# Two graph layers in one pipeline on one core: other diagonals, other head sums, other buffer counts, other orders

## The chip, the cores and the metric

The kernel runs on one core of a Trainium2 chip. The core has TensorE (PE, matrix products into PSUM, eight banks of 128 x 512 fp32), VectorE (DVE), ScalarE (ACT), GpSimd (POOL, SBUF only) and SyncE (SP), which here issues all DMAs. The metric is the device time of one execution, in microseconds. Input and output tensors lie in HBM.

## The reference

16 graphs of 512 nodes with 384 features. Two layers of a graph net with an adjacency in three parts, then a residual norm, then attention with 12 heads of 32 under the same adjacency, then a residual norm:

```python
adj_tri = jnp.triu(adj, k=1)
diag_mask = jnp.triu(adj, k=0) - adj_tri
for l in range(L):                       # 2 layers
    m_left = jnp.einsum('bsh,oh->bso', h, W_left[l])
    m_right = jnp.einsum('bsh,oh->bso', h, W_right[l])
    u_left = jnp.einsum('bih,bjh->bij', h, m_left) / temper
    u_right = jnp.einsum('bih,bjh->bij', h, m_right) / temper
    u = u_left * adj_tri + u_left * diag_mask + u_right * jnp.swapaxes(adj_tri, 1, 2)
    delta_exp_u = jnp.exp(u) * adj
    attention = delta_exp_u / (jnp.sum(delta_exp_u, axis=2, keepdims=True) + 1e-10)
    ctx = jnp.matmul(attention, jnp.einsum('bsh,oh->bso', h, W_lin[l]) + b_lin[l])
    h = jax.nn.relu(_layer_norm(ctx, ln_a[l], ln_b[l]))
...
scores = jnp.where(adj_e > 0, scores + beta * adj_e, -9000000000000000.0)
probs = jax.nn.softmax(scores, axis=-1)
out = jnp.einsum('bhqk,bhkd->bhqd', probs, v)
```

## The kernel before

Every operand of a product is held as a high and a low fp16 (or fp32r) part, and each product is three matmuls: high x high, high x low, low x high. So each result in PSUM is emptied twice: ScalarE writes the high part, VectorE the low part.

**Turns.** The program is a software pipeline over `TURNS` (-1 to 16). In turn n, layer 1 of graph n (stream B), layer 0 of graph n+1 (stream A), the projections (Q) and the attention of graph n-1 run side by side. Turns -1 and 0 have layers only, turn 15 (`drain`) one layer and attention, turn 16 (`last`) the rest of the attention alone.

**Orders.** Each engine runs its instructions strictly in the order of the program. `ORDERS` holds, for each engine and kind of turn, a string such as `F1 K2 B1`: take so many steps from that stream next. F is the first step of an attention unit (score product on TensorE, `masked_scores` on VectorE, `exp_scores` on ScalarE), K the later one (`pv`, `p_low`, `p_high`, and `turn_over` on SyncE), M the head sums, G TensorE's layer steps, S and G on SyncE the `put` and `get` of queries and keys. `order()` unrolls the strings. All that holds steps back is semaphores.

**Attention.** A unit is one head by 128 query rows; a graph has 48, in three groups of heads (m = 0, 1, 2) of 16 units. A unit takes a score bank `s % SCORES` (`SCORES = 4`): product (L765), mask and maximum (L1084), exp (L899), high part into `p_split[s % SPLITS]` (L906), low part (L1090), which frees the bank. Then SyncE issues a DMA transposition of `p_split` into `pT[s % TURNED]` (L610), and TensorE multiplies it with the values (L779, L781) into `heads_out`, one bank, four heads side by side, 66 columns each: two parts of 32 and the row sum. After four units `reduce` (L1099, L1101) adds the two parts and inverts the sums from PSUM, and GpSimd's `merge` (L1248, L1254) scales and adds them to the rows. `SPLITS = 3`, `TURNED = 4`.

**Stacks.** `get` fetches the queries and keys of a group of heads from `qk_dram` into `q_stack` and `k_stack`, which hold all 12 heads.

**Layers.** Results go through `BANKS = 3` work banks in turn (`FILL` numbers the fills). For a block of 128 rows j, step `u` makes the left product (columns 0 to (j+1) x 128) in one bank and the right product (columns j x 128 to 512) in the next. `exponents` on VectorE multiplies the left part before the diagonal with `edge` (L997), the diagonal of the left bank with `edge_diag` (L999), the right part with `edge` (L1002), and adds the diagonal (L1005). `edge_diag` and `edge` are cut by GpSimd's `select` (L1188, L1190). L823, L853 and L962 empty work banks too; `xb_lo` (L1067) is the low part of layer 1's input.

At the start the nine weights pass through `stage`, four slices laid over the two stacks.

## Time and profile before

| | us |
|---|---|
| three runs | 2215.21, 2216.48, 2219.09 (median 2216.48) |
| the profiled execution | 2214.64 |
| its span, first to last instruction | 2212.7 |

| engine | busy us | share of the span |
|---|---|---|
| PE | 1951.0 | 88% |
| DVE | 1871.9 | 85% |
| ACT | 1584.3 | 72% |
| POOL | 1158.3 | 52% |
| DMA (16 engines) | | 79% |

Busy time of an engine is the union of its instructions' records. Matmuls overlap, and so, a little, do neighbouring instructions of VectorE and ScalarE, so the sum of durations is more than the time taken. A wait `A <- B` is idle time of A's engine just before A, put down to B, which came last. The mean granted clock of TensorE over the span is 0.948 of 2.4 GHz.

### The profile page before, as it was taken

To read this page: it belongs to the slowest core of one execution; us is meant where nothing else is said; L and a number is where in the kernel's file an instruction comes from. 1 tells how busy PE (TensorE), PEld (TensorE's weight loads), DVE (VectorE), ACT (ScalarE), POOL (GpSimd) and SP (SyncE) were. 2 spreads that over 40 slices of the span, in tenths; PEclk is the share of its full clock that TensorE was granted. 3 is DMA by queue.
4 is the path that set the end of the run, shared out by engine and by line. 5 is a ranking of instruction groups with operands and counts; after the bars stand their busy time and mean duration, and the time that the engine had idled before them with its cause. 6 is when DMAs were issued, how large, how long until landed. Compare 5 with 4: busy or idle time off the path is not lost. (4 is left out here: it accounts for less than half of the span.)

```text
span 2212.7 us, 47657 instructions
## 1 busy us (share of the span) xinstructions
PE 1951.0 (88%) x16608; PEld 1247.1 (56%) x16608; DVE 1871.9 (85%) x4590; ACT 1584.3 (72%) x2842; POOL 1158.3 (52%) x1433
## 2 busy tenths in 40 slices
PE   6899899898989989898998989899898999989654
PEld 4566466565656656565665655556565555656332
DVE  4357989889898988989888898888989898988877
ACT  4347777877777787777768777686877777777665
POOL 4463555656455555645556465465646545554421
PEclk9899999999999999999999999999999999999665
DMA  5207898987878888787887888788887987977997
GB/s 192 65 21 167 142 183 170 179 179 153 184 144 190 173 178 182 147 184 148 181 178 160 186 148 192 146 184 173 164 186 154 187 155 173 174 161 156 176 180 146
DMA packets 942863, 361.80 MB, mean 164 GB/s; under 512 B 823968, under 2 KB 917920, under 8 KB 942624
## 3 DMA queue, kind: packets, MB, share of 16 engines
q1 hardware_dynamic: 942624, 358.77, 79.3%
q8 instruction: 131, 2.15, 0.4%
q14 instruction: 108, 0.88, 0.1%
HBM read 119.54 MB, written 37.75 MB: 71 GB/s over the span
## 5 line engine op out<-in xcount | busy, mean ns | idle before, releaser
L899 ACT ACTIVATE scores<-scores,neg_max 128x512 f32<-128x512 f32 x768 | 505.1, 667 | 230.2 <-DVE neg_max L1084 227.6
L1090 DVE SCALAR_TENSOR_TENSOR p_split<-scores,p_split 128x512 f16<-128x512 f32 x768 | 514.1, 680 | 78.5 <-ACT p_split L906 77.5
L1084 DVE CUSTOM_DVE_ANT_0 scores<-scores,bias 128x512 f32<-128x512 f32 x768 | 522.6, 697 | 46.1 <-PE scores L765 42.0
L906 ACT ACTIVATE p_split<-scores 128x512 f16<-128x512 f32 x768 | 452.8, 602 | 71.2 <-DMA pT<-p_split 68.0
L765 PE MATMUL scores<-k_stack,q_stack 96*128 96x512 f16 x768 | 278.0, 401 | 133.6 <-DVE p_split L1090 132.3
L779 PE MATMUL heads_out<-v_sb,pT 128*128 128x66 f16 x3072 | 265.4, 195 | 44.8 <-DMA pT<-p_split 30.1
L779 PEld LDWEIGHTS heads_out<-v_sb,pT 128*128 128x128 f16 x3072 | 222.3, 100 | 107.9 <-DMA pT<-p_split 42.0
L781 PE MATMUL heads_out<-v_sb,pT 128*128 128x34 f16 x3072 | 254.9, 182 | 0.0
L781 PEld LDWEIGHTS heads_out<-v_sb,pT 128*128 128x128 f16 x3072 | 206.1, 98 | 50.5 <-issue 6.0
L1248 POOL TENSOR_TENSOR heads<-heads,inv_sum 128x128 f32<-128x128 f32 x192 | 77.0, 401 | 275.9 <-DVE inv_sum L1101 275.8
L1220 POOL TENSOR_TENSOR erow<-erow,adjT_sb 128x512 f32<-128x512 f32 x128 | 163.7, 1279 | 70.4 <-ACT erow L840 70.4
L713 PE MATMUL work<-hl_hi,e_hi 128*128 128x386 f32 x512 | 186.9, 365 | 11.0 <-POOL e_lo L1210 10.9
L765 PEld LDWEIGHTS scores<-k_stack,q_stack 96*128 96x128 f16 x768 | 69.7, 98 | 210.2 <-DVE p_split L1090 162.2
L1215 POOL TENSOR_TENSOR hl_lo<-lin_rows,hl_hi 128x384 fp32r<-128x384 f32 x128 | 119.4, 933 | 127.0 <-ACT hl_hi L835 125.3
L1210 POOL TENSOR_TENSOR e_lo<-erow,e_hi 128x512 fp32r<-128x512 f32 x96 | 122.8, 1279 | 104.2 <-ACT e_hi L845 103.0
L962 DVE TENSOR_TENSOR hw_lo<-work,hw_hi 128x512 f16<-128x512 f32 x192 | 130.0, 684 | 55.3 <-ACT hw_hi L823 53.3
L714 PE MATMUL work<-hl_lo,e_hi 128*128 128x384 f32 x512 | 174.1, 340 | 0.0
L715 PE MATMUL work<-hl_hi,e_lo 128*128 128x386 f32 x512 | 174.0, 340 | 0.0
L823 ACT CAST hw_hi<-work 128x512 f16<-128x512 f32 x192 | 112.2, 585 | 62.1 <-PE work L650 61.0
L1205 POOL TENSOR_TENSOR bias<-bias,masked 128x512 f32<-128x512 f32 x64 | 81.3, 1271 | 125.0 <-ACT bias L910 125.0
L650 PE MATMUL work<-xb_hi,w_hi 128*128 128x512 f16 x288 | 110.5, 384 | 24.9 <-DVE xb_lo L1067 24.9
L1199 POOL TENSOR_SCALAR masked<-bias 128x512 f32<-128x512 f32 x64 | 123.4, 1929 | 9.6 <-DMA bias<-in_adj 4.3
(126 smaller groups left out, 5606.6 us busy)
## 6 DMA issues: line engine op xcount, KB each, us to landing
qk_dram<-qk_split SPq DMA_DIRECT2D x96, 256.0 KB, 2.8
q_stack<-qk_dram SPq DMA_DIRECT2D x144, 128.0 KB, 2.8
k_stack<-qk_dram SPq DMA_DIRECT2D x144, 128.0 KB, 3.1
adjT_sb<-in_adjT SPq DMA_DIRECT2D x64, 256.0 KB, 3.0
bias<-in_adj SPq DMA_DIRECT2D x64, 256.0 KB, 3.2
xT_stage<-in_xT SPq DMA_DIRECT2D x48, 256.0 KB, 3.6
rows<-in_x SPq DMA_DIRECT2D x16, 768.0 KB, 5.0
pT<-p_split SPq DMA_TRANSPOSE x768, 3.3
```

The source lines that it names most:

```text
L713: nc.tensor.matmul(work[b][:, 0:FEAT + 2], e_hi[:, j, cols], hl_hi[:, j, :], start=(j == 0), stop=False)
L714: nc.tensor.matmul(work[b][:, 0:FEAT], e_hi[:, j, cols], hl_lo[:, j, :], start=False, stop=False)
L715: last = nc.tensor.matmul(work[b][:, 0:FEAT + 2], e_lo[:, j, cols], hl_hi[:, j, :], start=False, stop=(j == NB - 1))
L765: nc.tensor.matmul(scores[s % SCORES][:, :], q_stack[0:3 * HD, h, i * P:(i + 1) * P], k_stack[0:3 * HD, h, :], start=True, stop=True).then ...
L779: nc.tensor.matmul(heads_out[:, cols], pT[:, s % TURNED, j, :], v_sb[:, j, h, :], start=(j == 0), stop=False)
L781: last = nc.tensor.matmul(heads_out[:, high], pT[:, s % TURNED, NB + j, :], v_sb[:, j, h, HD:], start=False, stop=(j == NB - 1))
L899: nc.scalar.activation(scores[s % SCORES][:, :], scores[s % SCORES][:, :], ACT.Exp, bias=neg_max[:, s % UNITS:s % UNITS + 1], scale=-1.0). ...
L906: nc.scalar.mul(p_split[:, s % SPLITS, 0, :], scores[s % SCORES][:, :], P_SCALE).then_inc(p_hi_done, 1)
L962: nc.vector.tensor_sub(hw_lo[:, side, m, :], work[b][:, :], hw_hi[:, side, m, :]).then_inc(emptied[b], 1)
L1084: nc.vector.tensor_tensor_reduce(out=scores[s % SCORES][:, :], in0=scores[s % SCORES][:, :], in1=bias[:, i, :], scale=-1.0 / SCORE_SCALE, ...
L1090: nc.vector.scalar_tensor_tensor(out=p_split[:, s % SPLITS, 1, :], in0=scores[s % SCORES][:, :], scalar=P_SCALE, in1=p_split[:, s % SPLITS ...
L1220: nc.gpsimd.tensor_mul(erow[:, r % E_ROWS, :], erow[:, r % E_ROWS, :], adjT_sb[:, j, :]).then_inc(e_done, 1)
```

## The change

1. `u` fills two work banks as before, but differently: fill `D` has the left product of the diagonal block alone (128 columns), fill `u` the left product before the diagonal and the right product from the diagonal on, in one bank. VectorE copies the diagonal's entries on or below the diagonal from the first bank into the second by a predicated copy with the constant mask `below`, and then makes one product of 512 columns with `edge`. `select` on GpSimd adds the two parts of `edge`'s diagonal block (`upper`).
2. The head sums: ScalarE copies 264 columns of `heads_out` to `sums` in SBUF, VectorE inverts the row sums there, GpSimd adds the two parts (`merge`). `pv` of the next group waits for the ScalarE copy (`summed`).
3. `q_stack` and `k_stack` hold two groups of heads (8 heads) in place of three; `get` of group t waits for the score products of group t-2.
4. `SPLITS` 3 to 6, `TURNED` 4 to 5, `SCORES` 4 to 3, `BANKS` 3 to 4. `stage` lies over `p_split` and `pT`; the first `p_high` and `turn_over` wait for the last weight.
5. All tables of `ORDERS` are new.

```diff
-BANKS = 3
-SCORES = 4
-SPLITS, TURNED = 3, 4
+BANKS = 4
+SCORES = 3
+SPLITS, TURNED = 6, 5
+STACKS = 2
...
     SCALAR: {
...
         'last': (
-            "Q1 P1 K1 F1 K2 Q1 F3 P1 K1 F1 K1 Q1 K1 F3 K2 F1 K1 F2 K2 F1 K1 F1 K2 F1 K2 F3 K1 F1 K2 F2 K1 F1 "
...
+            "Q1 K1 M1 K1 F1 K1 F2 K1 Q1 K1 F1 K1 F1 K1 M1 F1 K1 F1 P1 K1 F1 K1 P1 F2 K1 F1 K1 M1 K1 F1 K1 F2 "
...
-        q_stack = sb("q_stack", [P, HEADS, NODES], F16)
-        k_stack = sb("k_stack", [P, HEADS, NODES], F16)
+        q_stack = sb("q_stack", [P, STACKS * GROUP, NODES], F16)
+        k_stack = sb("k_stack", [P, STACKS * GROUP, NODES], F16)
...
             def get(a, m, side):
...
-                sp.wait_ge(put_done[side], 16 * (KB * a + m + 1))
-                if a:
-                    sp.wait_ge(qk_done, UNITS * (a - 1) + PER_GROUP * (m + 1))
+                t = KB * a + m
+                sp.wait_ge(put_done[side], 16 * (t + 1))
+                need(sp, qk_done, PER_GROUP * (t - STACKS + 1))
...
             def u(g, l, j):
...
+                bank_free(diag)
+                product(LEFT, work[d][:, 0:P], nodes).then_inc(work_ready, 1)
+                bank_free(f)
+                if j:
+                    product(LEFT, work[b][:, 0:j * P], slice(0, j * P))
+                product(RIGHT, work[b][:, j * P:], slice(j * P, NODES)).then_inc(work_ready, 1)
...
             def pv(s):
...
-                    need(pe, reduced, s // GROUP)
+                    need(pe, summed, s // GROUP)
...
+            def sums_of_heads(r):
+
+                act.wait_ge(pv_done, GROUP * (r + 1))
+                need(act, merged, r - 1)
+                nc.scalar.copy(sums[:, r % 2, :, :].rearrange("p h c -> p (h c)"),
+                               heads_out[:, 0:GROUP * V_COLS]).then_inc(summed, 1)
...
+            def diagonal(g, l, j):
...
+                wait_fill(dve, ("u", g, l, j))
+                nc.vector.copy_predicated(work[b][:, j * P:(j + 1) * P], below[:, :].bitcast(I32),
+                                          work[d][:, 0:P]).then_inc(emptied[d], 1)
...
             def exponents(g, l, j):
...
+                wait_emptied(dve, ("D", g, l, j))
+                nc.vector.scalar_tensor_tensor(out=erow[:, r % E_ROWS, :], in0=work[b][:, :], scalar=1.0 / (W_SCALE * TEMPER),
+                                               in1=edge[:, j, :], op0=ALU.mult, op1=ALU.mult).then_inc(emptied[b], 1)
...
-            def reduce(r):
...
+            def invert(r):
...
+                dve.wait_ge(summed, r + 1)
                 need(dve, merged, r - 1)
...
+                nc.vector.reciprocal(inv_sum[:, r % 2, :], sums[:, r % 2, :, 2 * HD]).then_inc(inverted, 1)
...
             def select(g, j):
...
+                pool.wait_ge(diag_cut, g * NB + j + 1)
+                nc.gpsimd.tensor_add(edge[:, j, cols], edge[:, j, cols], upper[:, :]).then_inc(selected, 1)
...
             def merge(r):
...
-                pool.wait_ge(reduced, r + 1)
+                pool.wait_ge(summed, r + 1)
+                nc.gpsimd.tensor_add(heads[:, r % 2, :, :], sums[:, r % 2, :, 0:HD], sums[:, r % 2, :, HD:2 * HD]).then_inc(heads_added, 1)
```

**Place 1: VectorE, turn 4, block j = 2 of stream A.** The numbers behind `work` and `scores` are banks; `ISA` with `scores` is `masked_scores`. Before:

```order
L1099 TENSOR_REDUCE heads<-heads_out 128x128
L1101 RECIPROCAL inv_sum<-heads_out 128x4
L1090 SCALAR_TENSOR_TENSOR p_split<-scores2,p_split 128x512
L1084 ISA scores1,neg_max<-scores1,bias 128x512
L1084 ISA neg_max 128x1
L997 SCALAR_TENSOR_TENSOR erow<-work2,edge 128x256
L999 SCALAR_TENSOR_TENSOR diag_part<-work2,edge_diag 128x128
L1002 SCALAR_TENSOR_TENSOR erow<-work0,edge 128x256
L1005 TENSOR_TENSOR erow<-erow,diag_part 128x128
```

The same block in the changed program (line numbers are its own, as in all its rows):

```order
L1130 SCALAR_TENSOR_TENSOR p_split<-scores2,p_split 128x512
L1130 SCALAR_TENSOR_TENSOR p_split<-scores0,p_split 128x512
L1124 ISA scores2,neg_max<-scores2,bias 128x512
L1124 ISA neg_max 128x1
L1052 TENSOR_TENSOR e_lo<-erow,e_hi 128x512
L1124 ISA scores0,neg_max<-scores0,bias 128x512
L1124 ISA neg_max 128x1
L1033 COPY_PREDICATED work1<-below,work0 128x128
L1045 SCALAR_TENSOR_TENSOR erow<-work1,edge 128x512
L1130 SCALAR_TENSOR_TENSOR p_split<-scores1,p_split 128x512
```

Four instructions of the block have become two, and the reduction is gone. `masked_scores` on bank 2 now stands one instruction behind the `p_low` that frees this bank.

**Place 2: ScalarE, last turn, from unit 729 on.** L899 and L906 are `exp_scores` and `p_high`. Before:

```order
L906 ACTIVATE p_split<-scores1 128x512
L899 ACTIVATE scores0<-scores0,neg_max 128x512
L906 ACTIVATE p_split<-scores2 128x512
L906 ACTIVATE p_split<-scores3 128x512
L899 ACTIVATE scores1<-scores1,neg_max 128x512
L906 ACTIVATE p_split<-scores0 128x512
L906 ACTIVATE p_split<-scores1 128x512
L899 ACTIVATE scores2<-scores2,neg_max 128x512
```

In the changed program L933 is `exp_scores`, L942 `p_high`, L948 the copy of the head sums:

```order
L942 ACTIVATE p_split<-scores0 128x512
L948 COPY sums<-heads_out 128x264
L942 ACTIVATE p_split<-scores1 128x512
L933 ACTIVATE scores2<-scores2,neg_max 128x512
L942 ACTIVATE p_split<-scores2 128x512
L933 ACTIVATE scores0<-scores0,neg_max 128x512
L933 ACTIVATE scores1<-scores1,neg_max 128x512
L928 CAST v_sb<-work3 128x4x4x32
L942 ACTIVATE p_split<-scores0 128x512
L942 ACTIVATE p_split<-scores1 128x512
L948 COPY sums<-heads_out 128x264
```

Three banks follow each other in place of four, and every fourth unit the copy stands among them; the copy belongs to a group whose last `p_high` lies some units back.

## Rows read from the trace of the kernel before

**Rows 1.** Stretches: us; PE, PEld, DVE, ACT, POOL busy (instructions); clock; DMA; GB/s

```profile
0.00:176.00 176.00, 142.82 (x797) 88.08 (x798) 83.36 (x164) 77.63 (x128) 83.95 (x91) 0.94 0.32 102
176.00:1997.00 1821.00, 1671.88 (x14506) 1077.43 (x14505) 1615.08 (x3999) 1369.98 (x2478) 1003.46 (x1239) 0.98 0.84 170
1997.00:2113.00 116.00, 87.27 (x811) 55.10 (x809) 98.16 (x243) 79.40 (x141) 50.50 (x63) 0.82 0.87 167
2113.00:2212.70 99.70, 49.05 (x498) 26.48 (x498) 75.27 (x188) 57.31 (x98) 20.43 (x42) 0.55 0.82 158
...
1086.00:1217.00 131.00, 119.93 (x1037) 76.86 (x1035) 115.25 (x287) 97.49 (x177) 72.19 (x89) 0.97 0.83 167
```

**Rows 2.** The instructions on `p_split`: count, min/median/max ns, first and last start

```profile
L906 ACT ACTIVATE p_split<-scores x768: 572/598/737, 176.2 to 2201.7; 128x512 f16<-128x512 f32 x192
...
L610 SPq DMA_TRANSPOSE pT<-p_split x768: 1231/1238/2687, 177.7 to 2203.0; - x192
...
DMA to landing us min/median/max: 3.0/3.3/5.8
```

**Rows 3.** Waits in 1086 to 1217 us: in total, times, longest us

```profile
PE scores L765 <- DVE p_split L1090: 6.5, 7, 2.1
...
PE work L650 <- DVE xb_lo L1067: 1.8, 2, 1.3
...
ACT p_split L906 <- DMA pT<-p_split: 1.6, 3, 0.9
```

**Rows 4.** Waits in the last turn, 2113 to 2212.7 us

```profile
PE scores L765 <- DVE p_split L1090: 23.8, 29, 2.5
...
ACT p_split L906 <- DMA pT<-p_split: 19.1, 25, 1.8
```

**Rows 5.** Timeline of VectorE, last turn: start us, us

```profile
2135.49 0.70 DVE L1084 CUSTOM_DVE_ANT_0 scores<-scores,bias 128x512 f32<-128x512 f32 x1 [0.80 <-issue]
2136.11 0.14 DVE L1084 DVE_READ_ACCUMULATOR2_ANT neg_max<- 128x1 f32 x1
2136.11 0.68 DVE L1090 SCALAR_TENSOR_TENSOR p_split<-scores,p_split 128x512 f16<-128x512 f32 x1
```

**Rows 6.** Groups by line, 1086 to 1217 us: busy us, mean ns, idle before

```profile
L1099 DVE TENSOR_REDUCE heads<-heads_out 128x128 f32<-128x256 f32 x12 | 5.0, 416 | 0.2 <-PE heads_out L781 0.2
...
L1002 DVE SCALAR_TENSOR_TENSOR erow<-work,edge 128x512 f32<-128x512 f32 (+3 forms) x8 | 3.9, 483 | 1.7 <-PE work L650 1.7
...
L1005 DVE TENSOR_TENSOR erow<-erow,diag_part 128x128 f32<-128x128 f32 x8 | 3.4, 423 | 0.3
...
L997 DVE SCALAR_TENSOR_TENSOR erow<-work,edge 128x128 f32<-128x128 f32 (+2 forms) x6 | 2.5, 412 | 0.0
...
L999 DVE SCALAR_TENSOR_TENSOR diag_part<-work,edge_diag 128x128 f32<-128x128 f32 x8 | 2.2, 279 | 0.0
```

**Rows 7.** VectorE by shape, whole run; and the instructions of L1005

```profile
L1002 DVE SCALAR_TENSOR_TENSOR erow<-work,edge 128x512 f32<-128x512 f32 x32 | 21.9, 686 | 14.5 <-PE work L650 14.5
...
L1005 DVE TENSOR_TENSOR erow<-erow,diag_part x128: 291/292/1342, 31.5 to 2025.8; 128x128 f32<-128x128 f32 x128
```

**Rows 8.** Groups by line, whole run

```profile
L1248 POOL TENSOR_TENSOR heads<-heads,inv_sum 128x128 f32<-128x128 f32 x192 | 77.0, 401 | 275.9 <-DVE inv_sum L1101 275.8
...
L853 ACT COPY nat<-work 128x386 f32<-128x386 f32 x128 | 63.3, 494 | 63.9 <-PE work L715 62.7
```

**Rows 9.** Timeline of TensorE, full turn: start us, us

```profile
1097.46 0.38 PE L765 MATMUL scores<-k_stack,q_stack 96*128 96x512 f16 x1
1097.67 0.22 PE L650 MATMUL work<-hw_hi,xb_hi 128*128 128x128 f16 x1
1097.73 0.22 PE L650 MATMUL work<-hw_lo,xb_hi 128*128 128x128 f16 x1
```

**Rows 10.** Groups by line, whole run, ScalarE

```profile
L899 ACT ACTIVATE scores<-scores,neg_max 128x512 f32<-128x512 f32 x768 | 505.1, 667 | 230.2 <-DVE neg_max L1084 227.6
```

More of the change, by code:

```diff
@@ L13 @@
 F16 = mybir.dt.float16
+I32 = mybir.dt.int32
 P = 128
@@ L115, in biases, with with_diagonals @@
     return [("bias",) + divmod(b, NB) for b in range(NB * n - lag, NB * (n + 1) - lag) if 0 <= b < NB * GRAPHS]
+def with_diagonals(steps):
+    for step in steps:
+        if step[0] == "u":
+            yield ("D",) + step[1:]
+        yield step
 def layer_chain(g, l, engine):
@@ L124, in layer_chain @@
     steps = []
-    for step in layer_fills(g, l):
+    for step in with_diagonals(layer_fills(g, l)) if engine == VECTOR else layer_fills(g, l):
         steps.append(step)
@@ L159, in streams @@
         return {"H": weights, "X": x, "A": a, "B": b, "Q": proj, "P": biases(n, 2),
[L160 removed]
+                "F": named(("exp",), units(n, 0)), "K": named(("hi",), units(n, SPLIT_LAG)),
+                "M": named(("sums",), merges(n))}
     if engine == VECTOR:
         return {"H": weights, "A": a, "B": b, "Q": proj, "F": named(("max",), units(n, 0)),
[L163 removed]
+                "K": named(("lo",), units(n, SPLIT_LAG)), "M": named(("invert",), merges(n)),
                 "N": named(("moments3", "finish"), rows_after(n))}
@@ L175, in streams @@
     puts += [("put", one, m, side) for m in (0, 1) for side in (LEFT, RIGHT)] if exists(one) else []
-    gets = [("get",) + put[1:] for put in puts]
+    gets = [("get", late, m, side) for m in (1, 2) for side in (LEFT, RIGHT)] if exists(late) else []
+    gets += [("get", one, 0, side) for side in (LEFT, RIGHT)] if exists(one) else []
     if n < 0:
@@ L391, in graph_layers @@
         edge = sb("edge", [P, NB, NODES], F32)
-        edge_diag = sb("edge_diag", [P, NB, P], F32)
-        diag_part = sb("diag_part", [P, P], F32)
+        upper = sb("upper", [P, P], F32)
+        below = sb("below", [P, P], F32)
         erow = sb("erow", [P, E_ROWS, NODES], F32)
@@ L419, in graph_layers @@
         pT = sb("pT", [P, TURNED, 2 * NB, P], F16)
+        sums = sb("sums", [P, 2, GROUP, V_COLS], F32)
         heads = sb("heads", [P, 2, GROUP, HD], F32)
@@ L484, in graph_layers @@
         put_done = [sem("q_put"), sem("k_put")]
-        stacked = [[sem(f"{side}_stacked{m}") for m in range(KB)] for side in "qk"]
+        stacked = [[sem(f"{side}_stacked{i}") for i in range(STACKS)] for side in "qk"]
         qk_done = sem("qk_done")
@@ L527, in e_lo_of_row @@
                 eng.wait_ge(e_lo_done, per * (NB - 1) + j)
-        stage = [q_stack[:, :, :].rearrange("p a b -> p (a b)")[:, i * 2 * KB * FEAT:(i + 1) * 2 * KB * FEAT].bitcast(F32)
-                 for i in (0, 1)]
-        stage += [k_stack[:, :, :].rearrange("p a b -> p (a b)")[:, i * 2 * KB * FEAT:(i + 1) * 2 * KB * FEAT].bitcast(F32)
-                  for i in (0, 1)]
+        spare = [p_split[:, :, :, :].rearrange("p s e n -> p (s e n)"), pT[:, :, :, :].rearrange("p s b n -> p (s b n)")]
+        stage = [spare[i // 2][:, i % 2 * 2 * KB * FEAT:(i % 2 + 1) * 2 * KB * FEAT].bitcast(F32) for i in range(4)]
         w_dram = [wl[0], wr[0], wlinT[0], wl[1], wr[1], wlinT[1], wq, wk, wv]
@@ L953, in _ @@
                         p_high(*at)
+                    elif kind == "sums":
+                        sums_of_heads(*at)
         @block.vector
@@ L996, in exponents @@
-                if j:
-                    nc.vector.scalar_tensor_tensor(out=erow[:, e, 0:j * P], in0=work[left][:, 0:j * P], scalar=c,
-                                                   in1=edge[:, j, 0:j * P], op0=ALU.mult, op1=ALU.mult)
-                nc.vector.scalar_tensor_tensor(out=diag_part[:, :], in0=work[left][:, j * P:(j + 1) * P], scalar=c,
-                                               in1=edge_diag[:, j, :], op0=ALU.mult, op1=ALU.mult).then_inc(emptied[left], 1)
-                wait_fill(dve, step, 1)
@@ L1002, in exponents @@
-                nc.vector.scalar_tensor_tensor(out=erow[:, e, j * P:], in0=work[right][:, j * P:], scalar=c,
-                                               in1=edge[:, j, j * P:], op0=ALU.mult, op1=ALU.mult).then_inc(emptied[right], 1)
-                wait_emptied(dve, step, 1)
-                nc.vector.tensor_add(erow[:, e, j * P:(j + 1) * P], erow[:, e, j * P:(j + 1) * P],
-                                     diag_part[:, :]).then_inc(z_done, 1)
+                wait_emptied(dve, ("D", g, l, j))
@@ L1140, in _ @@
                         lin(*at)
+                    elif kind == "D":
+                        diagonal(*at)
                     elif kind == "u":
```

126 lines of the change are left out of this document (69 added, 57 removed), and 71 rows, old and new, of the table ORDERS.

## The prediction

> **What bounds the kernel now.** I first read how long a turn lasts and what each engine does in it. The 14 full turns, in which attention of one graph runs beside a layer of each of the two next graphs, take 1821 us together, 130.1 us each; before them lie 176 us with layers only, after them a drain turn of 116 us and a last turn of 99.7 us with attention alone [rows 1]. The cuts are at every 48th `p_high`, the first of which starts at 176.2 us [rows 2]. In the full turn that I took as the sample (131 us) TensorE is busy 119.9 us, VectorE 115.3, ScalarE 97.5, GpSimd 72.2 [rows 1]. Next, who waits: of TensorE's idle 11 us, 6.5 us are spent in front of a score product until `p_low` (L1090) has emptied a score bank, seven times, and 1.8 us in front of a `W` product until VectorE has written `xb_lo` [rows 3]. Nearly all that TensorE lacks comes from VectorE being late. So neither is the bound alone: TensorE is close to full, and most of its holes are made by VectorE, which is nearly full too. ScalarE and GpSimd have 33 and 59 us to spare.
>
> The last turn is another regime. TensorE has the lower clock there (0.55 granted, so mostly 1.2 GHz) and is busy half the time, VectorE 75 of 99.7 us [rows 1]. ScalarE waits 25 times, 19.1 us, in front of `p_high` for the landing of a transposition, and TensorE 29 times, 23.8 us, for a score bank [rows 4]. The first is the origin: `p_split` has three buffers, and `p_high(s)` writes the one that transposition s-3 reads. `p_high` 0.60 us, `p_low` 0.68, issue to landing 3.3 [rows 2, 5]: about 4.7 us with the hand-overs, 1.56 us a unit with three buffers; measured between the first and last `p_high` of this turn it is (2201.7 - 2113) / 47 = 1.89 us [rows 1, 2].
>
> **The change, part by part (full turn).** *Diagonals.* A turn has eight rows of scores of the layers. Today VectorE does the left part (L997, six times), the diagonal (L999), the right part (L1002) and an addition (L1005): 2.5 + 2.2 + 3.9 + 3.4 = 12.0 us [rows 6]. In their place come eight products over 512 columns, 0.686 us each by the one full-width form of L1002 [rows 7], 5.5 us, and eight predicated copies of 128x128. No row shows a predicated copy. The nearest below is L999, one operand in PSUM and one in SBUF, 128x128, 0.279 us; the nearest above is L1005, 0.423 us on average [rows 6]. That is 2.2 to 3.4 us. L1005 has a median of 0.292 us and a maximum of 1.342 [rows 7]: most are as short as L999, some are held up. I take 0.28 us, since the copy has one SBUF and one PSUM operand like L999, hence 2.2 us. The Trainium skill ("SBUF — State Buffer", Who interferes with whom) says that a VectorE instruction with two SBUF inputs contends with a GpSimd instruction that reads SBUF, and one with a single SBUF input does not. The spread of L1005 agrees with it. By that rule the copy is safe at the low price, but the additions that the change gives GpSimd would hold up what VectorE still does with two SBUF inputs; the sum doesn't use it.
>
> *Head sums.* The reduction L1099, 5.0 us a turn, leaves VectorE [rows 6]. The reciprocal stays. VectorE's records fall by 17.0 and grow by 7.7 us (8.9 at the upper end): 9.3 us less. But a record overlaps the next: `max` starts at 2135.49, lasts 0.70, and `p_low` starts at 2136.11 [rows 5], 0.08 us earlier than its end. With 26 records fewer (42 go, 16 come) 2.1 us of that was never time. So VectorE gets **7 us** free a turn (6 at the other end). ScalarE gets 12 copies of 264 columns from PSUM. L853 copies 386 columns in 0.494 us [rows 8]; scaled by columns 0.34, not scaled 0.49; I take 0.41, as part of it is fixed: 4.9 us (4.1 to 5.9). ScalarE goes from 97.5 to 102.4 us: hidden, as it has 33 us idle, but `p_high` and `exp` stand behind a copy that waits for the fourth `pv` of a group, and `pv` of the next group waits for that copy. The order puts the copy some units later than the last high part of its group (place 2), so I cost the wait at nothing; without that cover it would be up to 0.5 us twelve times. GpSimd gets 12 additions of 128x128 and four for the diagonal of `edge`, by L1248 0.40 us each [rows 8], 6.4 us on 72.2: hidden in its idle time, except at the very end, where the last merge gets longer by 0.5 us.
>
> *TensorE.* For j = 1 to 3 the left product is cut in two, 27 matmuls more a layer, 54 a turn, with the same columns. The 128-column matmuls start 0.06 us apart, and one follows a matmul of 512 columns after 0.21 [rows 9]: the cost goes by columns, so the cut costs nothing, and at most the rounding of these rows, 54 x 0.01 = 0.5 us. I take 0.
>
> *Banks.* Score banks go from four to three, banks of the layers from three to four. A score bank is held from the product to the end of `p_low`. Even without any queueing that is 0.38 + 0.70 + 0.14 + 0.67 + 0.60 + 0.68 us and some hand-overs [rows 2, 5, 9, 10], 3.3 to 3.6 us. With three banks a unit can't be faster than 1.2 us; a full turn has 2.71. What can be lost is slack: VectorE used to have a bank to itself for up to 4 x 2.71 = 10.8 us, now 8.1. The order has been drawn up anew: place 1 shows `max` on bank 2 with one instruction (0.6 us) between it and the `p_low` that frees this bank, which just covers the product on TensorE (0.38 us).
>
> *p_split six, pT five.* In full turns ScalarE hardly waits for landings; 1.6 us a turn at most go [rows 3]. At the start these two buffers take the weights in the stacks' stead, so the first `p_high` and the first transposition wait for the last weight; at 176 us it is long split. *Stacks for two groups.* `get` of group t now waits for the score products of group t-2, and the transpositions are queued behind it on SyncE. In the order it stands some transpositions into group t-1, when those are long done, and at least three transpositions ahead of the first product of group t. Cost 0; were it late, each transposition behind it would be, and TensorE's next group.
>
> **From 7 us on VectorE to the turn.** It can't give much more than TensorE's waits for VectorE, 6.5 + 1.8 = 8.3 us [rows 3]; it can give nothing, if the waits stay where they are. VectorE itself has 15.7 us idle in the sample turn [rows 1], so not every us off it is one off the turn. I take 4.5 us, two thirds of the 7: 14 x 4.5 = **63 us**.
>
> **Drain turn.** One layer instead of two, 12 groups: VectorE loses 2.2 + 5.0 us of records, less overlap (19 x 0.08) 5.7; TensorE is only 75% busy. I take 8 us, as landings are waited for here too. **Last turn.** The loop over three split buffers goes. Next come: SyncE's issue of a transposition, 1.24 us [rows 2]; VectorE, 0.62 + 0.6 us; three score banks, 1.2 us. Three limits so close will not all be reached; I take 1.5 us a unit: 47 x (1.89 - 1.5) = 18 us (8 to 27), the longer merge included. **Start.** 176 us, layers alone, a fourth bank: 2 us (0 to 5). Sum: 63 + 8 + 18 + 2 = 91 us. The profiled execution took 2214.6 us (span 2212.7), the median of the runs is 2216.5: forecast 2216.5 - 91 = **2125 us**.
>
> **Rivals.**
> *R1, all of it arrives.* VectorE's lateness vanishes: 8.3 us a turn, drain 12, last turn 22, start 4: 116 + 12 + 22 + 4 = 154 us, 2062 us. For it: the waits on VectorE are nearly all that TensorE waits for. Against: ScalarE at 102 of 122 us would then make new ones.
> *R2, full turns don't move.* TensorE's waits move to other places (`exp` behind the new copies, work banks) and VectorE only idles more. Only the ends gain: 18 + 8 + 2 = 28 us, 2188 us. For it: VectorE already idles 15.7 us a turn beside a TensorE that waits for it.
> *R3, slower: the three score banks bind.* If queueing keeps the mean hold of a bank above three units of the forecast turn, 3 x 2.62 = 7.9 us, the unit follows the hold. Today the hold may be anything up to 10.8 us, and the seven waits a turn say that at times it is all of it. At 8.4 us a unit takes 2.8, a turn 134.4, 4.3 us more: 60 - 28 = 32 us slower, 2248 us. For it: the cover of one instruction in place 1. Against: 3.6 of 7.9 us are work.
> *R4:* new waits for the head sums or the stacks cancel the gain: around 2215.
>
> **How the numbers follow.** Forecast 0.55, with a range of its own of 2085 to 2165 (3 to 6.5 us a turn, last turn 8 to 27). R1 0.12, R2 0.15, R3 0.15, R4 0.03. The range 2050 to 2240 leaves out a third of R1 and half of R3, 0.12. A measurement of this kernel can tell some 0.2% from no change. Faster: 0.55 + 0.12 + 0.15 less a little for R2 = 0.81; same 0.03; slower 0.16.
>
> **What would show it.** In the profile of the changed kernel: full turns of 125 to 126 us; VectorE busy 106 to 107 us in each, ScalarE 102, GpSimd 79; predicated copies of 0.28 us; copies of sums of 0.41 us; TensorE's wait for a score bank under 6.5 us a turn; in the last turn no wait of `p_high` for a landing, and a unit of 1.5 us. The forecast is wrong if TensorE's wait for `p_low` grows (R3), if VectorE has its 7 us less and the turn stays at 130 us (R2), or if waits for `sums` or for the stacks stand among TensorE's first.

## The result: 2032.5 us, below the predicted range

| | before | after |
|---|---|---|
| runs, median (lowest to highest), us | 2216.48 (2215.21 to 2219.09) | 2032.54 (2032.47 to 2033.76) |
| span of the profiled execution, us | 2212.7 | 2032.0 |
| ratio, 95% interval | | 0.9174 (0.9156 to 0.9192) |

The gain is 184 us; 91 were forecast, and the range ended at 2050. Both profiles are cut at every 48th `p_high`, as in the prediction:

| | before | after | gain | forecast gain |
|---|---|---|---|---|
| start | 176.2 | 174.4 | 1.8 | 2 |
| 14 full turns | 1820.7 (130.05 each) | 1652.7 (118.05 each) | 168.0 | 63 |
| drain turn | 116.0 | 113.0 | 3.0 | 8 |
| last turn | 99.8 | 91.9 | 7.9 | 18 |

So the full turns gave 105 us more than forecast, and both ends gave less. The same stretches in the view by windows (us; PE, PEld, DVE, ACT, POOL busy; clock; DMA share; GB/s), to be laid beside [rows 1]; the last row is one full turn:

```profile
0.00:174.00 174.00, 139.95 (x870) 91.28 (x871) 77.64 (x140) 76.00 (x126) 85.63 (x99) 0.93 0.30 96
174.00:1827.00 1653.00, 1605.97 (x15266) 1091.81 (x15265) 1514.13 (x3634) 1408.86 (x2643) 1111.53 (x1461) 1.00 0.94 187
1827.00:1940.00 113.00, 91.32 (x837) 59.07 (x836) 92.53 (x226) 83.29 (x155) 57.81 (x77) 0.82 0.84 170
1940.00:2032.00 92.00, 47.63 (x504) 26.57 (x501) 72.28 (x177) 62.19 (x113) 26.23 (x55) 0.55 1.00 182
1001.00:1119.00 118.00, 114.94 (x1095) 78.07 (x1093) 108.27 (x261) 100.91 (x190) 79.66 (x106) 1.00 0.95 188
```

VectorE has 7.0 us less in a turn (115.25 to 108.27), just what was worked out; ScalarE's 100.9 and GpSimd's 79.7 are close to the 102 and 79 forecast. But the turn is 12.0 us shorter, not 4.5. The prices of the new operations, by line in that turn (busy us, mean ns, idle before):

```profile
L1290 POOL TENSOR_TENSOR heads<-sums 128x128 f32<-128x128 f32 x12 | 5.5, 460 | 1.7 <-ACT sums L948 1.6
L1045 DVE SCALAR_TENSOR_TENSOR erow<-work,edge 128x512 f32<-128x512 f32 x8 | 5.5, 684 | 0.3
...
L948 ACT COPY sums<-heads_out 128x264 f32<-128x264 f32 x12 | 4.8, 396 | 0.6 <-PE heads_out L815 0.6
...
L1033 DVE COPY_PREDICATED work<-below,work 128x128 f32<-128x128 int32 x8 | 2.4, 298 | 0.1
```

The predicated copy takes 0.298 us (0.28 taken), the copy of the sums 0.396 (0.41 taken). Waits in the same turn (in total, times, longest us):

```profile
ACT scores L933 <- DVE neg_max L1124: 10.0, 11, 1.7
...
DVE p_split L1130 <- ACT p_split L942: 3.4, 4, 1.5
...
PE work L675 <- DVE xb_lo L1107: 1.1, 3, 0.5
...
PE work L675 <- DVE xc_lo L1107: 1.0, 2, 0.7
...
PE scores L799 <- DVE p_split L1130: 0.9, 1, 0.9
```

TensorE's wait for a score bank is 0.9 us where it was 6.5 [rows 3]. In the last turn:

```profile
PE scores L799 <- DVE p_split L1130: 27.4, 27, 2.7
...
ACT sums L948 <- PE heads_out L815: 8.8, 5, 4.4
...
PE heads_out L813 <- DMA pT<-p_split: 7.9, 11, 1.5
...
PEld heads_out L813 <- ACT sums L948: 6.4, 7, 1.8
```

(PEld is TensorE's loading of weights.) `p_high` hardly waits for landings there any more: twice, 0.8 us in all, where it was 25 times and 19.1 us [rows 4]. Yet TensorE waits even longer than before for a score bank, 27.4 us for 23.8. Issue and landing of the transpositions, over the whole run (min/median/max):

```profile
L635 SPq DMA_TRANSPOSE pT<-p_split x768: 1231/1276/2833, 176.7 to 2021.8; - x192
...
DMA to landing us min/median/max: 3.0/3.5/8.0
```

**What "busy" hid.** In the timeline of TensorE after (start us, us) products of 512 columns are recorded 0.38 us long but start 0.22 apart:

```profile
1009.68 0.38 PE L675 MATMUL work<-xb_lo,w_hi 128*128 128x512 f16 x1
1009.90 0.38 PE L675 MATMUL work<-xb_hi,w_lo 128*128 128x512 f16 x1
1010.12 0.38 PE L799 MATMUL scores<-k_stack,q_stack 96*128 96x512 f16 x1
1010.34 0.19 PE L813 MATMUL heads_out<-v_sb,pT 128*128 128x66 f16 x1
```

So up to 0.16 us in front of a late product still counts as busy. I therefore took, for each shape, the 30th percentile of the interval from its start to the next start as its price, and call what is above the **stretch**, put down to the product that started late. For the 14 full turns, us a turn:

| | before | after |
|---|---|---|
| all products at their price | 112.3 | 112.4 |
| stretch | 17.8 | 5.7 |
| of it before score products | 7.4 | 1.3 |
| before `pv` | 2.6 | 1.2 |
| before `W` with `xb`, `xc` (first of each) | 2.5 | 2.4 |
| before transpositions of `nat` | 1.7 | 0.0 |
| before the u products with `xa` (three) | 1.9 | 0.0 |
| before `hl_lo x e_hi` | 0.8 | 1.5 |

TensorE does the same 112 us of work in both. Before, the view by windows showed 11 us idle in the sample turn; the stretch was 17.8. Part of that is the clock: granted 0.98 over the full turns before [rows 1] and 1.00 after, about 0.02 x 130 = 2.6 us a turn at most.

### The profile page after: what moved, and what is told of

Same layout as the page of the kernel before. It is cut to its first block, busy times and chain, and to the rows that moved or that the text cites. A ratio compares the mean times of both kernels' runs of the same rounds, so it can differ in the third digit from the quotient of the medians.

```text
span 2032.0 us, 49801 instructions
## 1 busy us (share of the span) xinstructions
PE 1884.9 (93%) x17472; PEld 1268.7 (62%) x17472; DVE 1756.6 (86%) x4174; ACT 1630.3 (80%) x3034; POOL 1281.2 (63%) x1691
## 4 chain that ended last, share of the span: by engine, by line
PE 63%; DVE 15%; POOL 6%; issue 5%; ACT 5%; DMA 4%; SPq 0%; DVEq 0%; POOLq 0%; ACTq 0%
PE work L675 37%; PE scores L799 6%; PE work L746 5%; PE work L748 4%; PE work L747 4%; PE heads_out L813 4%; DVE scores L1124 4%; DVE p_split L1130 4%; DMA pT<-p_split 3%; DVE rows L1086 2%; PE heads_out L815 2%; DVE hw_lo L1007 1%; POOL nat L1273 1%; POOL nat L1271 1%; PE work L761 1%
## 5 line engine op out<-in xcount | busy, mean ns | idle before, releaser
L933 ACT ACTIVATE scores<-scores,neg_max 128x512 f32<-128x512 f32 x768 | 516.1, 677 | 172.6 <-DVE neg_max L1124 171.6
L1124 DVE CUSTOM_DVE_ANT_0 scores<-scores,bias 128x512 f32<-128x512 f32 x768 | 529.0, 695 | 70.0 <-PE scores L799 56.0
L942 ACT ACTIVATE p_split<-scores 128x512 f16<-128x512 f32 x768 | 458.8, 608 | 8.6 <-DMA pT<-p_split 0.8
L799 PE MATMUL scores<-k_stack,q_stack 96*128 96x512 f16 x768 | 298.0, 397 | 60.7 <-DVE p_split L1130 56.9
L813 PE MATMUL heads_out<-v_sb,pT 128*128 128x66 f16 x3072 | 257.0, 194 | 23.0 <-DMA pT<-p_split 18.2
L813 PEld LDWEIGHTS heads_out<-v_sb,pT 128*128 128x128 f16 x3072 | 218.2, 99 | 61.1 <-DMA pT<-p_split 22.4
L815 PE MATMUL heads_out<-v_sb,pT 128*128 128x34 f16 x3072 | 247.4, 182 | 0.0
L815 PEld LDWEIGHTS heads_out<-v_sb,pT 128*128 128x128 f16 x3072 | 202.4, 98 | 52.5 <-issue 7.9
L746 PE MATMUL work<-hl_hi,e_hi 128*128 128x386 f32 x512 | 198.3, 387 | 12.1 <-POOL e_lo L1252 11.9
L799 PEld LDWEIGHTS scores<-k_stack,q_stack 96*128 96x128 f16 x768 | 76.0, 99 | 123.0 <-DVE p_split L1130 60.4
L1266 POOL TENSOR_TENSOR deviation<-var_floor,half 128x4 f32<-128x4 f32 x32 | 33.0, 1030 | 176.8 <-DVE var_floor L1066 176.8
L675 PE MATMUL work<-hw_lo,xa_hi 128*128 128x128 f16 (+3 forms) x528 | 128.0, 263 | 0.0
```

Source lines behind the costliest of these rows:

```text
L675: last = nc.tensor.matmul(dst, a(k), b(k), start=(k == 0 and j == 0), stop=(k == KB - 1 and j == 2))
L746: nc.tensor.matmul(work[b][:, 0:FEAT + 2], e_hi[:, j, cols], hl_hi[:, j, :], start=(j == 0), stop=False)
L799: nc.tensor.matmul(scores[s % SCORES][:, :], q_stack[0:3 * HD, slot, i * P:(i + 1) * P], k_stack[0:3 * HD, slot, :], start=True, stop=True ...
L813: nc.tensor.matmul(heads_out[:, cols], pT[:, s % TURNED, j, :], v_sb[:, j, h, :], start=(j == 0), stop=False)
L815: last = nc.tensor.matmul(heads_out[:, high], pT[:, s % TURNED, NB + j, :], v_sb[:, j, h, HD:], start=False, stop=(j == NB - 1))
L933: nc.scalar.activation(scores[s % SCORES][:, :], scores[s % SCORES][:, :], ACT.Exp, bias=neg_max[:, s % UNITS:s % UNITS + 1], scale=-1.0). ...
```

## The experiments

Each number is the median; the interval is that of the ratio to the kernel before. "Turn" is the mean of the 14 full turns in the profile. "Rows" of an order, old or new, are its strings in `ORDERS`. The theories for the 7.5 us a turn that were not forecast (12.0 less 4.5) are: **A**, VectorE's relief is worth more than I took; **B**, the new order; **C**, the split and transposed buffers; **D**, the fourth layer bank.

**1. VectorE's relief alone, in the old order.** `b_low384`, and `b_low256` with 256 for 384:

```diff
-  nc.vector.scalar_tensor_tensor(out=p_split[:, s % SPLITS, 1, :], in0=scores[s % SCORES][:, :], ...
+  nc.vector.scalar_tensor_tensor(out=p_split[:, s % SPLITS, 1, 0:384], in0=scores[s % SCORES][:, 0:384], ...
```

> The kernel before, old order and old buffers, with only VectorE's load cut: p_low works on 384 of its 512 columns (the low part of the last 128 keys of each unit is zero instead, so that part of the computation is left out). At 0.13 us for 128 columns of p_low, 48 a turn, VectorE loses about 6.4 us a full turn, nearly the 7 us that the change frees. Theory A (TensorE's real floor is 113 us a turn, and VectorE's lateness alone holds the turn at 130): the turn falls by more than VectorE loses or by about as much, 7 to 12 us, and the time is 2050 to 2115 us, with the dips of TensorE's clock fewer. Theory B (the new order and the extra buffers gave the gain beyond 4.5 us): the turn falls by at most two thirds of 6.4, 4.3 us, time 2150 to 2200 us. Theory C (the six split buffers): full turns fall by under 3 us here, time above 2170 us. The last turn should change by under 5 us in all theories, since landings bind there.

> The kernel before with p_low on 256 of 512 columns (the low parts of the last 256 keys left out), 12.8 us less on VectorE a full turn; with 6.4 us less the turn fell by 3.2. If VectorE's load holds the old turn: another 3 us or more a turn, under 2130 us. If the old order holds it (Theory B): the second 6.4 us bring half of the first or less, 2145 to 2173 us.

Measured: 2173.4 us (0.9804, 0.9789 to 0.9818), turn 127.4; and 2161.2 (0.9748, 0.9731 to 0.9764), turn 127.0. The views by windows of one turn of each:

```profile
1076.00:1203.00 127.00, 118.37 (x1044) 76.92 (x1041) 110.57 (x288) 98.54 (x179) 71.97 (x89) 0.99 0.85 175
```

```profile
1067.00:1194.00 127.00, 118.37 (x1041) 76.63 (x1040) 105.74 (x287) 98.28 (x178) 71.85 (x89) 0.99 0.84 174
```

VectorE's records fall by 4.7 and 9.5 us (less than the 6.4 and 12.8 expected), the turn by 2.7 and 3.1. The second step brings 0.4 us a turn: the old order gives hardly more than 3 us for VectorE. The stretch before score products falls only from 7.4 to 5.6 and 4.7 us. As a share, 2.7 / 4.7 = 0.57 is close to the two thirds that I had taken. Theory A falls; B and C both stand.

**2. The new kernel with the old load on VectorE.** `a_oldload`, its core, shortened:

```diff
-  nc.vector.copy_predicated(work[b][:, j * P:(j + 1) * P], below[:, :].bitcast(I32), work[d][:, 0:P])
-  nc.vector.scalar_tensor_tensor(out=erow[:, r % E_ROWS, :], in0=work[b][:, :], ...
+  (the left part, the diagonal, the right part and the addition as in the kernel before)
+  nc.vector.tensor_reduce(idle_heads[:, :, :], sums[:, r % 2, :, 0:2 * HD]..., op=ALU.add)
```

> The kernel after, new order, banks and buffers, with VectorE's load put back: the diagonals by four VectorE operations as before, and beside the new head sums a reduction of the old shape whose result nobody reads, at the place of the reciprocal (nothing of the result is left out). VectorE does about 17 us of records a turn more and 7.7 less, as before; ScalarE's copies and GpSimd's additions stay. Theory A (VectorE's relief is the gain): full turns go back to 125 to 130 us, time 2130 to 2200 us, and TensorE waits again for p_low. Theory B or C (order and buffers carry the gain beyond 4.5 us a turn): the turn is at most 4.5 to 5 us longer than 118, time 2095 to 2105 us at most.

Measured: 2087.3 us (0.9414, 0.9400 to 0.9428), turn 121.4. One turn by windows, and its waits:

```profile
1024.00:1146.00 122.00, 116.24 (x1043) 75.86 (x1042) 115.58 (x289) 101.43 (x191) 78.63 (x101) 1.00 0.92 182
```

```profile
PE scores L793 <- DVE p_split L1129: 2.5, 4, 1.1
...
PE work L755 <- DVE diag_part L1038: 1.1, 1, 1.1
```

VectorE is as busy as in the kernel before (115.6 against 115.3), and the turn is still 8.7 us shorter than 130.05. So **129 of the 184 us** need none of VectorE's relief; the relief gives the other 55, by the spans 46 of them in full turns (3.3 each) and 4 in the drain turn. My expectation for theory B or C, at most 2105 us, holds.

`a_oldload` keeps more of the change than rows, buffers and banks: the copy of the head sums on ScalarE, GpSimd's additions and the stacks for two groups. The copy can account for a small part of the 8.7 us. In the kernel before, the first `pv` of a group of four waits until VectorE has read `heads_out`; in its sample turn:

```profile
PE heads_out L779 <- DVE inv_sum L1101: 0.8, 1, 0.8
```

Over its full turns this makes 1.1 us of the stretch a turn; in `a_oldload` it is gone. The clock (1.00 for 0.98) is in the 8.7 us too.

**3. Banks.** `a_banks34`:

```diff
-BANKS = 4
-SCORES = 3
+BANKS = 3
+SCORES = 4
```

> The kernel after with three banks for the layers and four for the scores, the split of the kernel before, in the new order (drawn up for 4 and 3). Theory D (the fourth layer bank carries part of the gain): turns longer by 3 us or more and the 174 us of start longer by 5 to 15, time above 2080 us; TensorE waits for layer banks. Theory A: VectorE empties banks early enough, time within 15 us of 2033, and the fourth score bank gives nothing in full turns, perhaps 2 to 6 us in the last turn, if the three score banks bind there (1.71 us a unit).

Measured: 2104.1 us (0.9493, 0.9479 to 0.9507), turn 122.8, 4.8 more. The stretch moves from the score products (0.1 us a turn) to the layers' (4.0 before the u products, 1.3 before `ident x rows`); the last turn takes 89.7, 2.2 less than with three. So in this order a fourth layer bank in place of a fourth score bank is worth 4.8 us a turn, and the score banks bind in the last turn by 2 us. The start is 2.4 us longer, not 5 to 15.

**4. Buffers, in the new order.** `a_wait3` sets both limits, `a_hi3` and `a_hi4` only the first (3 or 4), `a_tr4` only the second:

```diff
-  if s >= SPLITS:
-      wait_turned(act, s - SPLITS)
+  if s >= 3:
+      wait_turned(act, s - (3 if s < 700 else SPLITS))
...
-  need(sp, pv_done, s - TURNED + 1)
+  need(sp, pv_done, s - (4 if s < 700 else TURNED) + 1)
```

> The kernel after, in which up to unit 699 (all full turns and most of the drain) p_high waits for the transposition three units back and a transposition for the pv four units back, as with three split and four transposed buffers; from unit 700 on as in the kernel after. Theory C (the six and five buffers carry part of the gain in full turns): turns longer by 3 us or more, time above 2075 us, with ScalarE waiting for landings again. Theory A or B: landings are no limit in full turns (1.6 us a turn in the kernel before), so the turn grows by 0 to 1.5 us, time 2033 to 2055 us.

> The kernel after, in which up to unit 699 only p_high waits as with three split buffers (for the landing of the transposition three units back); transposed buffers stay five. In the kernel after 44% of the high parts of full turns start before the transposition three units back has landed (issue plus 3.4 us). Theory C1 (of the 22 us a turn that the run with both limits lost, the split buffers carry nearly all): 2300 to 2345 us. Theory C2 (the transposed buffers carry half or more): 2150 to 2200 us.

> The same with four in place of three split buffers up to unit 699. In the kernel after 7% of the high parts start before the landing four units back, by 4.7 us a turn in all. If each such wait reaches TensorE: 2033 + 14 x 4.7 = 2099 us; if the slack behind takes half of it, 2050 to 2070 us. If the count of buffers alone (and not how many the order needs at once) mattered, it would lie midway to the run with three, above 2150 us.

> The kernel after, in which up to unit 699 only the transposition waits as with four transposed buffers (for the pv four units back). Theory C1: within 15 us of 2033 us, 2030 to 2048. Theory C2: 2150 us or more, with transpositions queued on SyncE behind one that waits for pv.

| | time, us | ratio, interval | turn | above 118.05 |
|---|---|---|---|---|
| `a_wait3` | 2341.5 | 1.056 (1.0536 to 1.0583) | 139.8 | 21.8 |
| `a_hi3` | 2248.2 | 1.0125 (1.0102 to 1.0148) | 134.1 | 16.1 |
| `a_hi4` | 2077.7 | 0.9365 (0.9346 to 0.9384) | 121.5 | 3.5 |
| `a_tr4` | 2059.5 | 0.9287 (0.9263 to 0.9310) | 119.9 | 1.9 |

With the buffer limits of the kernel before, the kernel after is 125 us slower than the kernel before. One turn of `a_hi3` by windows, and its waits:

```profile
1117.00:1254.00 137.00, 120.42 (x1095) 79.41 (x1094) 108.99 (x262) 100.90 (x190) 80.04 (x105) 0.96 0.81 162
```

```profile
ACT p_split L942 <- DMA pT<-p_split: 21.0, 11, 5.0
PE scores L799 <- DVE p_split L1130: 8.4, 5, 4.5
```

`p_high` waits for landings, behind it stand `p_low` and the score bank, and TensorE waits for these. VectorE's load is untouched (109.0 us), yet the page names VectorE as the one that TensorE waits for: just the sign by which I had read the kernel before. `a_hi3` came out under its expectation (2300 to 2345): both limits together cost more than their sum, 309 us over the kernel after against 216 + 27 by the medians. Its profiled execution took 2264.6 us, 16 above its median, so 16.1 is some 1 us a turn too much. `a_hi4` lies between its two expectations: 3.5 of the 4.7 us a turn arrive. `a_tr4` is 12 us above the end that I gave.

**5. Buffers, in the old order.** `b_split64`:

```diff
-SPLITS, TURNED = 3, 4
+SPLITS, TURNED = 6, 4
```

> The kernel before, old order, with six split buffers instead of three (transposed buffers stay four). In its full turns only 2% of the high parts start before the landing three units back, since the order keeps them apart. Theory B (the order has to make use of the buffers): full turns fall by under 1 us, only the last turn gains, where ScalarE waits 19 us for landings: 8 to 20 us, so 2190 to 2210 us. Theory C (the buffers by themselves decouple): full turns fall by 3 us or more, 2150 us or less.

Measured: 2210.2 us (0.9971, 0.9957 to 0.9985), turn 129.5, last turn 99.8. Six split buffers alone give 6 us, and these in full turns: the last turn didn't move, against all that I expected. Its waits there:

```profile
PE scores L765 <- DVE p_split L1090: 23.0, 27, 2.5
PE heads_out L779 <- DMA pT<-p_split: 18.3, 23, 2.0
```

ScalarE's 19.1 us for landings are gone, and TensorE's `pv` waits 18.3 us for the same landings instead. The difference between 4 and 5 can be counted in the traces. How many transpositions are under way (issued less than 3.4 us ago, or not yet issued) when a `p_high` of a full turn starts:

| share of the high parts with at least | 3 under way | 4 | 5 |
|---|---|---|---|
| before | 2% | 0 | 0 |
| `b_split64` | 3% | 0 | 0 |
| after | 44% | 7% | 2% |

The old rows keep high parts so far apart that three buffers do, and further buffers go all but unused. The new rows need four to five.

**6. Is it that high parts come early?** Of the high parts of full turns 60% stand behind one to three later units' `exp` on ScalarE in the old rows, 10% behind one in the new ones, and a score bank is held 9.5 us on average before and 6.2 after. `b_prompt6` rewrites only the places of the high parts on ScalarE and of the low parts on VectorE, with six split buffers, `b_prompt3` with three. ScalarE's row for a full turn, its start:

```diff
-  "P1 K1 B1 F1 K1 B1 K1 F1 B1 F2 B2 P1 K1 B1 K1 B1 F1 ...
+  "P1 K1 B1 K1 F1 B1 K1 F1 B1 K1 F1 K1 F1 B2 P1 B2 K1 F1 ...
```

> The kernel before with six split buffers, and in its full turns and the drain turn ScalarE's row rewritten so that every high part stands ahead of the next unit's exp (before, 60% of them stand behind one to three later exps; in the kernel after 10% behind one), and VectorE's row so that a low part stands behind at most one later max (before, 58% behind two or three). Nothing else is moved: VectorE's load, banks and TensorE's row are those of before. Theory B1 (the old order kept high parts late, as three buffers force it to, and that held score banks 9.5 us and stretched TensorE): turns fall by 4 to 9 us and the hold of a bank to under 7.5 us, time 2080 to 2150 us. Theory B2 (the gain of the new order is in where the layers' work stands, or in their fourth bank): turns within 1 us, 2195 to 2225 us.

> The same rewritten rows with the three split buffers of the kernel before. Theory B1: early high parts then wait for landings, as in the kernel after with three (+13 to +16 us a turn there), and ScalarE's wait for landings grows from 1.6 us a turn to over 10: slower than before, 2250 us or more. If the buffers do not matter for it: as the run with six, within 10 us.

Measured: 2262.2 us (1.0199, 1.0180 to 1.0218), turn 133.1; and 2370.9 (1.0688, 1.0665 to 1.0712), turn 139.9. Theory B1 falls in its first half: early high and low parts alone shorten the hold only from 9.4 to 8.4 us and cost 3.6 us a turn against `b_split64`. Here the stretch before `pv` (3.2 us), the u products with `xa_hi` (2.8) and `nat` (2.6) grows: what now stands behind the steps that were moved forward comes late. At least three transpositions are under way at 17% of the high parts of `b_prompt6`, against 44% after. B1's second half holds: three for six buffers costs 6.8 us a turn in these rows, where it cost 0.6 in the old ones. ScalarE's wait for landings is 6.7 us in one turn of `b_prompt3`, not the 10 that I expected. Theory B2, turns within 1 us, falls too.

**7. What holds the kernel after.** `a_low256` is the edit of experiment 1 with 256 columns in the kernel after. `a_half` moves only the high half of a transposition, from the sixth unit on:

```diff
-  sp.dma_start_transpose(out=pT[:, s % TURNED, :, :], in_=p_split[:, s % SPLITS, :, :].rearrange("p e k -> p (e k)"))
+  sp.dma_start_transpose(out=pT[:, s % TURNED, 0:NB, :], in_=p_split[:, s % SPLITS, 0, :])
```

> The kernel after with p_low on 256 of 512 columns, 12.8 us less on VectorE a full turn. TensorE's products started one behind the other fill 113 us of the 118. If what is left of TensorE's waits is VectorE's: turns of 114 to 116 us, 1975 to 2010 us. If not (floor reached, rest is hand-overs): within 10 us of 2033 us.

> The kernel after in which each transposition past the fifth moves only the high half of its split buffer, 512 of 1024 columns (the low halves that TensorE reads are those of the first five units, so that part of the computation is left out). In the last turn of the kernel after the DMA engines' busy share is 1.00 and a unit takes 1.71 us where 1.5 were predicted; in its full turns the share is 0.95. If the DMA engines set the last turn: a unit of 1.5 us or less there, the turn 10 us shorter or more, time under 2022 us. If VectorE and the order set it: the last turn falls by under 3 us. If landings also hold full turns, these fall by more than 1 us each, and the time is under 2010 us.

`a_low256`: 2010.6 us (0.9061, 0.9042 to 0.9080), turn 116.8, less of a gain than the 114 to 116 us that one theory gave, more than the other's. One turn by windows:

```profile
1000.00:1117.00 117.00, 115.01 (x1096) 78.06 (x1095) 97.26 (x263) 100.43 (x190) 79.32 (x105) 1.00 0.96 191
```

The stretch before score products goes to 0.1 us, the rest (4.4) stays: 11 us less on VectorE (97.3 for 108.3) brings 1.2 us a turn.

`a_half`: 2025.5 us (0.9152, 0.9139 to 0.9166). Full turn and last turn by windows:

```profile
1001.00:1118.00 117.00, 113.98 (x1090) 77.65 (x1089) 107.73 (x259) 99.92 (x189) 79.73 (x105) 1.00 0.58 136
```

```profile
1936.00:2025.00 89.00, 47.13 (x505) 26.60 (x503) 72.20 (x177) 62.34 (x113) 26.47 (x56) 0.55 0.58 115
```

The DMA engines' busy share falls from 0.95 and 1.00 to 0.58 and the median landing from 3.5 to 2.5 us, but the turn only by 0.2 us and the last turn by 2.3 (91.4 in the repeat below, 89.1 here). The bytes moved don't set the full turn, nor most of what the last turn takes beyond the forecast.

**8. More buffers still.** `SPLITS, TURNED = 6, 6` (`a_s66`), `5, 6` (`a_s56`), and the kernel after once more.

> The kernel after with six transposed buffers instead of five (split buffers stay six). Four instead of five cost 27 us. If each further buffer still decouples SyncE's queue from TensorE's pv: 2015 to 2028 us. If five were enough for this order: 2029 to 2036 us.

> The kernel after with five split buffers and six transposed ones, the same memory in all. In full turns of the kernel after 1.8% of the high parts start before the landing five units back, by 0.1 us a turn in all, so five should do there; in the last turn 23% do. Expected: full turns as with six, the last turn up to 5 us longer, 2025 to 2042 us.

> The kernel after once more, on the chip of the three runs beside it, so that a few us can be told apart: 2030 to 2036 us.

Measured: 2032.1 us (0.9182, 0.9169 to 0.9196), 2031.9 (0.9179, 0.9165 to 0.9193) and 2030.9 (0.9178, 0.9162 to 0.9193). The same within 0.1%: six and five are enough for these rows, and five and six do as well. No version that computes everything beat the kernel after.

## Why the prediction was wrong

**The step that failed** is "From 7 us on VectorE to the turn". It priced the full turn by VectorE's relief alone: "It can't give much more than TensorE's waits for VectorE, 6.5 + 1.8 = 8.3 us", and put everything else in the diff at nothing. Two things were wrong in it.

*The ceiling.* 8.3 us were idle time as the page shows it, after the modelled end of the last matmul. From start to start, TensorE's products fill 112.3 of 130.05 us. The right ceiling was 17.8 us, and 12.0 of it came. Even R1, "all of it arrives", stopped at 2062 us. The Trainium skill ("Perfetto Trace Analysis", Identifying the Most-Contended Engine) says that the busy share of matmuls is no good measure of how near the roofline a kernel is, because they are pipelined. The trace agrees: 92% busy before (119.9 of 131 us) with 86% of the time priced (112.3 of 130.05), and I had not weighed it. The Trainium skill gives as its reason there that pipelined products look smaller in the trace. Here they look larger, recorded 0.38 us long and started 0.22 apart.

*The cause.* That `p_low` comes last before a score product was taken to mean that VectorE is nearly full. With VectorE's load unchanged, the rest of the change, the new rows with their buffers and banks above all, already brings the turn to 121.4 us (experiment 2); up to 1.1 us of that can be the copy of the head sums. This term, 8.7 us a turn or 122 in all, stood in the sum as zero. The relief, forecast at 4.5 us a turn, measured 3.3 on top of it (46 for 63 us), and 2.7 in the old rows for two thirds of it (experiment 1): that term was a little high.

**The buffers.** "In full turns ScalarE hardly waits for landings; 1.6 us a turn at most go" is true of the old rows (experiment 5: 0.6 us a turn), and no price of the buffers in the new ones: some 15 to 16 us a turn for split buffers beyond three, 1.9 for the fifth transposed one. The missing wait showed that the old order gets by with three buffers, not what more of them are worth in another order. The Trainium skill ("Perfetto Trace Analysis", Optimization Strategy) says that the same gap coming back on an engine that should be saturated can mean too few buffers; the seven waits a turn for a score bank [rows 3] were such gaps, but experiment 5 shows that more buffers don't close them without other rows. The same goes for the fourth layer bank, which I put at nothing in full turns: taken back for a score bank, it costs 4.8 us.

**What isn't settled.** Rows, buffers and banks were drawn up together, and each was tried alone against the others' old or new state, so their prices don't add. New rows with few buffers lose, more buffers in old rows give 6 us, and early high parts in old rows lose. What in the new rows uses the buffers so well, beyond the earlier high parts, was not isolated: the rows of all five engines differ, and I tried one feature of them. The old rows with four layer banks and three score banks, and the copy of the head sums and the smaller stacks alone, were not tried.

**The parts, one by one.** Predicated copy, copy of the sums, the busy times of three engines and VectorE's 7 us: right, within 7% each. (The copy has one SBUF and one PSUM input like L999, but unlike it writes PSUM: 0.298 us for 0.28.) GpSimd's new addition took 0.46 us for 0.40. ScalarE's copy, whose wait for `pv` I put at nothing, waits 0.6 us in the full turn of the sample. The split left product at 0: right, 112.3 against 112.4 us of TensorE. TensorE's wait for a score bank "under 6.5 us": 0.9. Turn of 125 to 126 us: 118.05.

**Last turn.** 18 us forecast, 7.9 came; a unit takes (2020.4 - 1940.1) / 47 = 1.71 us for 1.5. "The loop over three split buffers goes" was the wrong first cause: experiment 5 took it away and got nothing, since `pv` then waited for the same landings. What is next is R3's mechanism: a bank is held 4.85 us there, where I had worked out 3.3 to 3.6, and 4.85 / 3 = 1.62 us a unit, close to 1.71. Four score banks take 2.2 us off this turn, halved transpositions 2.3; neither explains the rest. A term that I put at nothing shows here: ScalarE's copy of the sums waits 8.8 us for `pv`. The longest wait (4.4 us) comes after the last high part; the other four, 4.4 us together, hold up the `exp` and `p_high` behind them. The next group's `pv` waits in turn for the copy (6.4 us in front of its weight loads). No run took this wait away, so what it costs the turn stays open.

**The rivals.** R2 falls (turns moved by 12 us). R3, which I gave 0.15, falls for full turns: the hold is 6.2 us, under the 7.9 from which it would bind. It is 6.2 with four score banks as well (`a_banks34`), so the rows set it, not the number of banks, and I had carried the hold of the old rows over to the new. R4 falls: `sums` and the stacks are not among TensorE's waits in the full turn. R1 was nearest in kind, and also too small.

## What to carry to other kernels

If an engine waits for another's last step, don't price the removal of load by that wait alone: see what that step itself had waited for, and whether the order places it late. A change that redraws an order and adds buffers has to be priced as one thing, with TensorE's start-to-start time as the floor and everything above it as the ceiling of the gain. A resource for which nobody waits now may be the one that another order needs most; count how many of it are in use at once before and after, which can be read from the order that the changed kernel builds.

## What the runs showed of the hardware

The DMA engines' busy share is no measure of their limit. For the last turn it was 0.82 before and 1.00 after, with the same units and 6% more bytes in the window (182 GB/s over 92.0 us against 158 over 99.7); with half the columns it fell to 0.58, and the time of the run by 0.3%.

A product with two SBUF inputs on VectorE got slower: `e_lo`, unchanged in shape, over the whole run before ...

```profile
L1012 DVE TENSOR_TENSOR e_lo<-erow,e_hi 128x512 fp32r<-128x512 f32 x32 | 27.1, 847 | 2.4 <-ACT e_hi L845 2.4
```

... and after:

```profile
L1052 DVE TENSOR_TENSOR e_lo<-erow,e_hi 128x512 fp32r<-128x512 f32 x32 | 38.2, 1193 | 3.7 <-ACT e_hi L879 3.6
```

It took 1057 ns in `a_oldload` and 1330 in `a_hi3`, which give GpSimd nearly the same work at other moments, and 824 in `b_split64`. The Trainium skill ("SBUF — State Buffer", Who interferes with whom) says that such an instruction contends with GpSimd's reads of SBUF. The traces agree. Before, the 14 of the 32 that have no instruction of GpSimd beside them all took 678 to 681 ns; one was beside GpSimd for 6% of its time and took 678, and the other 17 took 830 to 1753. After, only one has none beside it (694 ns); of the 31 others one took 699 and 30 took 919 to 1573. What stands beside them is mostly not the additions that the change gives GpSimd but its older work, `erow`, `hl_lo` and the cutting of `edge`, which the new rows place there. It costs 11 us of VectorE's time in all. No run took GpSimd's work away.

TensorE's granted clock was 0.98 over the full turns of the kernel before and of `a_hi3` (stretch 17.8 and 21.7 us a turn), 0.95 in `a_wait3` and `b_prompt3` (27.4 and 27.8), and 1.00 in the kernel after and in `a_oldload` (5.7 and 9.1). So the kernels with the longest stretch are those with spells of the lower level; in the kernel before about 2.6 us a turn at most hang on it.
